# The tiles of W1 and W2 move from GpSimd's DMA queue to SyncE's

**Profile.** How to read it: one execution, slowest core, us unless ns; L and a number is a source line. 1 busy time by engine, 2 the same in 40 slices (tenths; PEclk the granted TensorE clock), 3 DMA queues, 4 the chain that set the end, 5 groups by cost and what they waited for, 6 DMA issues and landing times.

```text
span 2867.3 us, 54685 instructions; the slowest of 8 cores (2848.4 to 2867.3 us)
## 1 busy us (share of the span) xinstructions
PE 2777.6 (97%) x21664; PEld 1124.9 (39%) x21664; DVE 1049.0 (37%) x1340; ACT 2307.8 (80%) x2237; POOL 717.0 (25%) x917
## 2 busy tenths in 40 slices
PE   6999999999998999999999999999999999999988
PEld 2444333333343334343443344433433343434343
DVE  3423333243333433443234333442244334432442
ACT  3322999999998999999999999999999999999410
POOL 0000000222232312251234123322333122512454
PEclk9999999999999999999999999999999999999999
DMA  9726998424463446444564457344634464445457
GB/s 286 258 96 149 158 164 155 140 100 137 148 222 125 166 145 208 181 168 142 164 210 140 155 189 238 137 144 136 230 137 166 151 221 163 166 134 167 139 168 239
DMA packets 119211, 483.35 MB, mean 169 GB/s; under 512 B 18096, under 2 KB 37680, under 8 KB 99120
## 3 DMA queue, kind: packets, MB, share of 16 engines
q0 software_dynamic: 67600, 240.21, 29.5%
q1 hardware_dynamic: 51360, 239.64, 24.2%
HBM read 453.60 MB, written 61.87 MB: 180 GB/s over the span
## 4 chain that ended last, share of the span: by engine, by line
PE 86%; issue 4%; DVE 4%; DMA 3%; ACT 2%; SPq 1%; POOL 0%; DVEq 0%; ACTq 0%; POOLq 0%
PE ps_od L429 35%; PE pf L369 16%; PE ps_s L400 15%; PE pf L368 10%; PE ps_od L427 3%; PE ps_s L299 3%; PE pf L316 2%; ACT es_sb L642 2%; PE ps_od L316 1%; DMA w_sb<-w_scr 1%; DMA h_sb<-x 1%; DVE dd_sb L786 1%; SPq L933 1%; DMA xst<-xt 1%; DMA xst<-wv 0%
## 5 line engine op out<-in xcount | busy, mean ns | idle before, releaser
L642 ACT ACTIVATE es_sb<-ps_s 128x1024 bf16<-128x1024 f32 x2048 | 2076.7, 1023 | 207.6 <-PE ps_s L400 95.5
L429 PE MATMUL ps_od<-es_sb,v_sb 64*128 64x512 bf16 x7008 | 1804.6, 378 | 0.0
L429 PEld LDWEIGHTS ps_od<-es_sb,v_sb 64*128 64x128 bf16 x7008 | 595.4, 94 | 652.4 <-PE ps_od L429 281.7
L400 PE MATMUL ps_s<-q_sb,k_sb 64*128 64x512 bf16 x4096 | 782.2, 378 | 31.3 <-ACT es_sb L642 11.8
L1068 POOL DMA_DIRECT2D w_sb<-w_scr x768 | 418.9, 547 | 1497.3 <-PE pf L369 1153.9
L369 PE MATMUL pf<-w_sb,hT_sb 64*128 64x512 bf16 x2824 | 725.0, 377 | 0.0
L369 PE MATMUL pf<-h1T_sb,w_sb 64*128 64x512 bf16 x2520 | 649.7, 378 | 0.0
L888 DVE TENSOR_SCALAR hT_sb<-pf,b_pp 128x512 bf16<-128x512 f32 x256 | 190.2, 743 | 522.1 <-PE pf L369 422.3
L400 PEld LDWEIGHTS ps_s<-q_sb,k_sb 64*128 64x128 bf16 x4096 | 200.7, 94 | 361.5 <-issue 109.5
L369 PEld LDWEIGHTS pf<-w_sb,hT_sb 64*128 64x128 bf16 x2824 | 261.9, 94 | 142.3 <-issue 1.0
L776 DVE COPY raw_sb<-ps_od 128x512 f32<-128x512 f32 x64 | 44.3, 692 | 726.5 <-PE ps_od L427 726.5
(11 more groups left out here) (72 smaller groups left out, 1554.0 us busy)
## 6 DMA issues: line engine op xcount, KB each, us to landing
w_sb<-w_scr POOLq DMA_DIRECT2D x768, 256.0 KB, 4.2
v_sb<-v_scr SPq DMA_DIRECT2D x64, 1536.0 KB, 7.7
k_sb<-k_scr SPq DMA_DIRECT2D x56, 1024.0 KB, 10.9
xst<-xt SPq DMA_DIRECT2D x16, 1024.0 KB, 12.9
w_scr<-w POOLq DMA_DIRECT2D x32, 512.0 KB, 11.8
h_sb<-x SPq DMA_DIRECT2D x32, 512.0 KB, 15.2
y<-h_sb SPq DMA_DIRECT2D x32, 512.0 KB, 10.3
v_scr<-vst POOLq DMA_DIRECT2D x8, 1536.0 KB, 7.2
```

The lines of the kernel that those rows point to most:

```text
L400: m = e.matmul(ps_s[g % 2][:, hh * 512:(hh + 1) * 512], k_sb[p % 2][hh * 64:(hh + 1) * 64, kc * 128:(kc + 1) * 128], q_sb[hh * 64:(hh + 1) ...
L429: m = e.matmul(ps_od[hh][:], vals, probs, start=(kc == 0 and part == "lo"), stop=(kc == 31 and part == "hi"), tile_position=(r.start, 0))
L642: e.activation(es_sb[g % NES][:], ps_s[g % 2][:], AF.Exp, scale=SCALE,).wait_op(pe_s, g + 1, "sem-ge").then_inc(act_exp, 1)
```

**Starting point.**

| | before |
|---|---|
| device time, median of 3 | 2865.84 us (2861.24 to 3074.87) |
| device time of the profiled execution | 2868.86 us |
| span of its slowest core (core 4) | 2867.3 us |
| spans of the eight cores | 2848.4 to 2867.3 us |
| TensorE matmul busy | 2777.6 us, 97% |
| ScalarE busy | 2307.8 us, 80% |
| VectorE busy | 1049.0 us, 37% |
| GpSimd busy | 717.0 us, 25% |
| GpSimd's queue (software) | 240.21 MB, 29.5% of 16 DMA engines' span |
| SyncE's queue (hardware) | 239.64 MB, 24.2% of 16 DMA engines' span |

**Task.**

```python
q = _split_heads(x @ Wq + bq, h)
k = _split_heads(x @ Wk + bk, h)
v = _split_heads(x @ Wv + bv, h)
pattern = jnp.einsum('bhid,bhjd->bhij', k, q) * scale
prob = jax.nn.softmax(pattern, axis=-2)
out = jnp.einsum('bhis,bhid->bhsd', prob, v)
...
attn = concat @ Wo + bo
x = _layernorm(x + attn, axis=-1)
h = gelu(x @ w1 + b1)
x = _layernorm(x + (h @ w2 + b2), axis=-1)
```

**Change tried.** SyncE now issues the loads of the `w_sb` tiles, with the same waits, at the same steps and in the same sequence as GpSimd did; within a step they come ahead of the stores of y. The wait for the casts of W1 and W2 goes with them, from step 120 of the first block's attention on GpSimd to step 128 on SyncE. GpSimd keeps the additions to `h_sb` and the casts.

```diff
+        def sp_load_w(e, n):
+
+            if n >= NW:
+
+                pq, c = (n - NW) // NWB, (n - NW) % NWB
+                q4, i = (c - NHC) // 16, (c - NHC) % 16
+                if c < NHC:
+                    e.wait_ge(pe_fill, group(pq, G_F1 + c) + 1)
+                elif i == 15:
+                    e.wait_ge(pe_fill, f2_group(pq, q4, 1) + 1)
+                else:
+                    e.wait_ge(pe_w2, 15 * (4 * pq + q4) + i + 1)
...
+            e.dma_start(w_sb[n % NW][:], src).then_inc(ld_w[n % NW], 16)
...
         def sp_post(e, pq):
-            l = 0
...
+            n = NWB * pq - 16 + NW if pq else 0
+            end = NWB * (pq + 1) - (0 if pq == NQ - 1 else 16 - NW)
+            for l in range(len(QUOTA)):
+                while n < end and load_due(n) <= l:
+                    sp_load_w(e, n)
+                    n += 1
+                for b, tt, place in places:
+                    if place == l:
+                        sp_store_y(e, b, tt)
+                yield
+            while n < end:
+                sp_load_w(e, n)
+                n += 1
             if pq == NQ - 1:
...
+                sp_store_y(e, pq, 2)
+                sp_store_y(e, pq, 3)
...
+                if J == 128:
+                    e.wait_ge(cast_w1, 16 * 16)
+                    e.wait_ge(cast_w2, 16 * 16)
...
         def gp_post(e, pq):
-
-            n = NWB * pq - 16 + NW if pq else 0
-            end = NWB * (pq + 1) - (0 if pq == NQ - 1 else 16 - NW)
             for l in range(len(QUOTA)):
-                while n < end and load_due(n) <= l:
-                    gp_load_w(e, n)
-                    n += 1
...
-            while n < end:
-                gp_load_w(e, n)
-                n += 1
...
-                if J == 120:
-                    e.wait_ge(cast_w1, 16 * 16)
-                    e.wait_ge(cast_w2, 16 * 16)
```

More of the change, by code:

```diff
@@ L953, in sp_load_v, with load_due @@
             e.dma_start(v_sb[b][:], v_d[p * 128:(p + 1) * 128, :]).then_inc(ld_v[b], 16)
+        def sp_load_w(e, n):
[8 more added lines that the diff above has]
+                    e.wait_ge(pe_w2, 15 * (4 * pq + q4) + i + 1)
+            c = n % NWB
+            if c < NHC:
+                src = w1s_d[c * 128:(c + 1) * 128, :]
+            else:
+                row = (((c - NHC) // 16) % 2) * 16 + (c - NHC) % 16
+                src = w2s_d[row * 128:(row + 1) * 128, :]
+            e.dma_start(w_sb[n % NW][:], src).then_inc(ld_w[n % NW], 16)
+        def load_due(n):
+            if n < NW:
+                return 0
+            pq, c = (n - NW) // NWB, (n - NW) % NWB
+            if c < NHC:
+                return due(U_F1 + 8 * c + 8)
+            q4, i = (c - NHC) // 16, (c - NHC) % 16
+            return due(f2_place(pq, q4)[1] + F2_SEQ.index((1, 2 * i + 1)) + 1)
         def sp_attention(e, J):
@@ L987, in sp_attention, with sp_store_y @@
                     e.dma_start(h_sb[qc % 2][tt][:], x_d[t0:t0 + 128, :]).then_inc(ld_h[qc % 2], 16)
+        def sp_store_y(e, pq, tt):
+            e.wait_ge(dve_y, 4 * pq + tt + 1)
+            t0 = pq * 512 + tt * 128
+            e.dma_start(y_d[t0:t0 + 128, :], h_sb[pq % 2][tt][:]).then_inc(out_y[pq % 2], 16)
         def sp_post(e, pq):
-            l = 0
             places = [(pq, 0, due(U_F2 + 128) + 4), (pq, 1, due(U_F2 + 128) + 5)]
@@ L993, in sp_post @@
                 places = [(pq - 1, 2, due(U_F1 + 16) + 4), (pq - 1, 3, due(U_F1 + 24) + 4)] + places
-            if pq == NQ - 1:
[L995 to L1002, removed]
+            n = NWB * pq - 16 + NW if pq else 0
[11 more added lines that the diff above has]
+                n += 1
+            if pq == NQ - 1:
+                sp_store_y(e, pq, 2)
+                sp_store_y(e, pq, 3)
         def sp_program(e):
@@ L1048, in gp_cast @@
             e.dma_start(dst[r0:r0 + 256, :], src[r0:r0 + 256, :]).then_inc(signal, 16)
[L1050 to L1078, removed]
         def gp_add_bo(e, pq, tt):
```

**After the run.** Run time went up by 0.52%.

The changed kernel takes 2884.39 us, median of 5 runs, against 2867.02 us for the kernel before in the same comparison. The ratio is 1.0052, 95% interval 1.0034 to 1.0071: slower, by about 15 us. Medians count every run; ratios leave out those in which the cores of one die ran at a lower clock.

A forecast was written before the change was run, and what follows sets the result against it. TensorE was taken to bound the kernel, busy over 261 of 264 us; about +8 us of new waits against about -7 us of today's gave +1 us, so 2867 us, between 2848 and 2895.

The forecast's parts named there:

- +8 us of new waits: Over seven blocks, late W tiles were to add 0 to 3 us of TensorE waiting each, about +8 us.
- -7 us of old ones: TensorE's present waits for W1 and W2 tiles, 7.1 + 6.3 us in the whole span, were to shrink by about 7 us.
- What bounds the kernel: Between 900 and 2484 us TensorE was taken as the bound, busy over 261 us in every stretch of 264 us.
- Where the new waits come from: At pair starts, tiles would stand behind V, K, Q, x and y stores in one queue, and behind SyncE's pair-end waits.
- How late the tiles come after their issue: Tiles behind V, K and Q should land after 11 to 13 us instead of 4.0; x adds 5 us once a block.
- The slack: In the W2 stage a buffer comes free about seven steps of 2.2 us before its next use, about 15 us.
- What the change wins: Faster loads could win at most TensorE's tile waits, 7.1 + 6.3 us in the whole span; about -7 us was counted.
- its relief: GpSimd losing its part in the loads was worth nothing by itself: busy 77 of 264 us, it sets nothing.
- The other side that was named: Tiles behind x 3 us late, later ones staying late: 9 us per block, 2930 us; slower by over 2% had chance 0.10.
- Its second half: In the case of 9 us per block and 2930 us, SyncE itself would be held at the waits for y.

**Why the prediction was right in its frame and wrong in one term.**

The prediction was 2867 us, between 2848 and 2895, most likely within 2%: practically no change, from +8 us of new waits against -7 us of old ones that would go. The kernel came out 0.52% slower (medians of 2884.39 and 2867.02 us). That it lies in the range is in part luck: on the slowest core the new waits cost 27.1 us in place of 8, and 14.1 us came back in place of 7, so two terms that were both too small partly offset each other.

The main cause of the measured outcome is order, in SyncE's program and in its queue. Near the end of each block, SyncE issues V, K and Q of the next pair and x of the next block, some 4.7 MB, at once, and with the change the W2 tiles that TensorE needs next come behind them. In the burst of the second block two of them went out 4.3 and 4.5 us later than GpSimd had sent them, and the tiles behind x then landed in 16.7 us instead of 7.4 us after their issue. The second landed 22.5 us after the load of V, before 9.1 us; TensorE stood still for it from 18.0 us on. On the slowest core six such pairs lost 27.1 us. Giving back just the 70 tiles issued in these bursts to GpSimd moved the kernel from 1.0052 to 0.9961 of the time before.

*What bounds the kernel.* Right: in the kernel before TensorE was busy 261 of 264 us, so a wait of it costs at once; and a wait of 5.7 us cost 7.5 us, since its granted clock fell to 0.71 over the 5 us in which the gap ended.

*Where the new waits come from.* Right: the pair start with x behind it, and not the median tile, which got slightly faster (4.2 to 4.0 us).

*How late the tiles come after their issue.* Right: 11 to 13 us behind V, K and Q and 5 us more behind x were estimated, and 12.3 us and 16.7 us were measured in the second block's burst (10.6 to 13.0 us and 13.6 to 16.0 us in the five others).

*The slack.* This is the step that failed: "this slack is about 15 us. Nearly all delayed tiles should arrive in time". The figure was good: from the moment a buffer came free to the moment in which TensorE stood still for the new tile, the traces have some 16 us or more. But the landing times beside it count from the issue, and the time between the free buffer and the issue was put at nothing. GpSimd had issued 0.5 us after the buffer was free; SyncE, at its wait for the end of the pair and then at the issues of V, K, Q and x, came to these two tiles 4.9 and 5.0 us after (3.0 us at the least in the other bursts). So only 11.4 and 12.2 us were left at the issue, and 5.0 + 16.7 = 21.7 us stood against 17.2 us: 4.5 us too late, and TensorE waited 4.62 us. Without the late issue the 16.7 us would have been about even with the slack (of the 17.2 us TensorE stood 1.0 us for the tile before); that is arithmetic, since no run takes away the late issue alone. (The two loads of V that the step was taken from lie 35.2 us apart, not 35.3; that changes nothing.) So the term "0 to 3 us on each of seven blocks, about +8 us" was mis-sized: it measured 1.0 to 7.5 us on six blocks, 27.1 us on the slowest core.

*What the change wins.* TensorE's old waits for tiles, 7.1 + 6.3 us, were taken for the most that could come back, and about half of them was counted, -7 us. On the slowest core 4.3 + 9.8 = 14.1 us came back. Both waits came from GpSimd's order of work, while the prediction called its relief worth nothing by itself. GpSimd stood 10.84 us at an addition that waited for x, the tiles behind it went out late, and TensorE's 7.1 us of waits there made a pair 9.8 us longer. At the end of the span a tile stood behind 6.2 us of GpSimd's own work, and TensorE waited 3.8 us for it. On core 1, where TensorE had no wait of the first kind, the end of the span gained 6.0 us (248.0 to 242.0), and 6.3 us of waits for tiles in attention came with the change: from the third load of V to the end it took 2543.8 us before and 2543.1 us after. With x loaded at step 65 of the block instead of step 113, the changed kernel took 0.9954 of the time before and the kernel before with the same move 0.9981 (an interval that reaches 1), so the change is not bad by itself; it is bad together with x at step 113.

*The other side that was named.* It was the right mechanism: tiles late behind x. It gave 9 us a block and 2930 us in all; the worst block lost 7.5 us. Its second half, SyncE held at the waits for y, did not happen: with the stores of y issued by GpSimd the kernel stayed at 1.0065. SyncE was held all the same, at the end of the pair and at the issues of V, K, Q and x.

*Was it really the order?* Three runs say so together. With V, K, Q and x issued by GpSimd and the tiles alone with y in SyncE's queue, the tiles went out 0.06 us after their buffers were free, landed in 9.5 us, and the waits for tiles in attention went, so it is neither SyncE's kind of queue nor the size of the burst. With x alone taken out of SyncE's queue, nothing was won (1.0053): x through the other queue slowed K ahead of the tiles from 11.4 to 14.8 us, and the tiles still took 16.9 us. With x at another time, the tiles behind V, K and Q landed in 8.0 us in the same place, and the two tiles of the second block's burst 13.0 and 11.2 us after their buffers were free, inside the slack. So a tile is late when it stands behind V, K and Q, in SyncE's program and in their queue, while x moves too, in whichever queue x is.

The Trainium skill, page "DMA: Bandwidth & Descriptors", section "Queues, rings and completion order", says that each DMA engine takes turns between the queues that have work and consumes the descriptors of one queue in ring order. The trace agrees: 7.4, 7.8 and 9.5 us for tiles whose queue held nothing large ahead of them, 16.7 and 16.9 us for tiles behind V, K and Q.

**What to carry to other kernels.**

A queue is an order as well as a path: before moving small urgent loads into a queue with large loads that can wait, look for the moment of the largest burst, not for the median landing time, and compare the landing there with the time from issue to need, read from a trace and not counted in steps. Count also how long the new issuing engine takes to come to the load: here 3.0 to 5.4 us after the buffer was free in place of 0.5 us. If both must share the queue, move the large load to a stage in which a tile lasts longer; here that one number, step 65 for step 113, turned +0.52% into -0.46%. And an issuing engine that also computes holds up every load behind a computation that waits, as GpSimd did in the kernel before.

**What was not expected of the hardware.**

Taking 2 MB out of a queue and sending it at the same time through another one brought the tiles behind nothing: 16.7 us became 16.9 us. The same tile of 256 KB is cut differently by the two queues: from the profile pages, 768 tiles took 67600 - 6160 = 61440 packets through GpSimd's queue, 80 each, and 161952 - 51360 = 110592 through SyncE's, 144 each. No run isolates what that costs; the tiles alone in SyncE's queue landed in 9.5 us in the burst against 7.4 and 7.8 us in GpSimd's. SyncE's issues also stretch in the burst, the one of K from 0.38 us at the next pair to 1.24 us.
